# Attention's norm factor by one sum and one power on POOL, and the third block's sum moved ahead of clip

## The diff under test

The scale of 1/sqrt(D) goes into ScalarE's Square, so the sum over a head is already a mean of squares of the unscaled values. The factor of each unit (the scale of the quantized input and weight) is no longer multiplied in; in its place eps is divided once by the unit's square (`epsu`), and POOL does one add and one power where it did multiply, add, power, multiply. On VectorE the sum of block 2's squares now stands ahead of clip and round rather than behind them.

```diff
-                    dve.scalar_tensor_tensor(unit2[:, :], unit[:, :], 1 / D, unit[:, :], ALU.mult, ALU.mult)\
+                    dve.scalar_tensor_tensor(unit2[:, :], unit[:, :], 1 / EPS, unit[:, :], ALU.mult, ALU.mult)\
                         .then_inc(s["wscale_done"], 1)
+                    dve.wait_ge(s["wscale_done"], 2)
+                    dve.reciprocal(epsu[:, :], unit2[:, :]).then_inc(s["epsu_done"], 1)
...
-                        act.activation(sq[:, (r * NN + c) % 2, :], bk, ACT.Square).then_inc(s["sq_done"], 1)
+                        act.activation(sq[:, (r * NN + c) % 2, :], bk, ACT.Square, scale=SCALE).then_inc(s["sq_done"], 1)
...
                     pool.tensor_tensor(var[:, r % 2, c, :], ssq[:, r % 2, c, :],
-                                       unit2[:, j:j + 1].unsqueeze(2).to_broadcast(shape), ALU.mult)\
-                        .then_inc(s["pool_var"], 1)
+                                       epsu[:, j:j + 1].unsqueeze(2).to_broadcast(shape), ALU.add).then_inc(s["pool_var"], 1)
                     pool.wait_ge(s["pool_var"], e)
-                    pool.tensor_tensor(vareps[:, r % 2, c, :], var[:, r % 2, c, :],
-                                       epsc[:, 0:1].unsqueeze(2).to_broadcast(shape), ALU.add).then_inc(s["pool_ve"], 1)
-                    pool.wait_ge(s["pool_ve"], e)
-                    pool.tensor_tensor(root[:, r % 2, c, :], vareps[:, r % 2, c, :],
-                                       neghalf[:, 0:1].unsqueeze(2).to_broadcast(shape), ALU.pow).then_inc(s["pool_pw"], 1)
-                    pool.wait_ge(s["pool_pw"], e)
                     after(pool, "norm_done", NN * (N - 2) + (NN if q else 1))
-                    pool.tensor_tensor(rstd[:, r % 2, c, :], root[:, r % 2, c, :],
-                                       unit[:, j:j + 1].unsqueeze(2).to_broadcast(shape), ALU.mult)\
-                        .then_inc(s["rs_done"], 1)
+                    pool.tensor_tensor(rstd[:, r % 2, c, :], var[:, r % 2, c, :],
+                                       neghalf[:, 0:1].unsqueeze(2).to_broadcast(shape), ALU.pow).then_inc(s["rs_done"], 1)
...
-                run_slots(dve, [(1, dve_max), (1, dve_sub), (2, dve_norm(1)), (2, dve_norm(2)), (3, dve_squares(0)), (3, dve_squares(1)), (1, dve_sum), (1, dve_recip), (1, dve_prob), (-1, dve_cat), (-1, dve_clip), (-1, dve_round), (3, dve_squares(2)), (3, dve_norm(0)), (-2, dve_residual), (-2, dve_stats)], early)
+                run_slots(dve, [(1, dve_max), (1, dve_sub), (2, dve_norm(1)), (2, dve_norm(2)), (3, dve_squares(0)), (3, dve_squares(1)), (1, dve_sum), (1, dve_recip), (1, dve_prob), (-1, dve_cat), (3, dve_squares(2)), (-1, dve_clip), (-1, dve_round), (3, dve_norm(0)), (-2, dve_residual), (-2, dve_stats)], early)
```

More of the change, by code:

```diff
@@ L123, in build @@
         unit2 = sb("unit2", [P, 5], F32, attn)
+        epsu = sb("epsu", [P, 5], F32, attn)
         rsm = sb("rsm", [P, KP], F32, attn)
@@ L132, in build @@
                  "ptev_done pt_done cev_done pv_done catq_done x1_done po_done ssq_done sq_done exp_done rs_done "
-                 "mx_done sum_done rc_done clip_done pool_var pool_ve pool_pw ve3 rs3 rw_in zero_set xbuf_zero "
+                 "mx_done sum_done rc_done clip_done pool_var epsu_done ve3 rs3 rw_in zero_set xbuf_zero "
                  "iota_done a_done ones_set before_set mv3_done n3_done xT_done t3_done router_done both_done "
@@ L477, in build @@
             var = sb("var", [P, 2, NN, HC], F32, ph)
-            vareps = sb("vareps", [P, 2, NN, HC], F32, ph)
-            root = sb("root", [P, 2, NN, HC], F32, ph)
             rstd = sb("rstd", [P, 2, NN, HC], F32, ph)
```

## The program it belongs to

```python
def _ln(x, w, b):
    mu = jnp.mean(x, axis=-1, keepdims=True)
    var = jnp.mean(jnp.square(x - mu), axis=-1, keepdims=True)
    return (x - mu) * jax.lax.rsqrt(var + EPS) * w + b
...
q = _ln(_fp8_linear_pertensor(ln_out, wq, wq_scale, q_in_scale).reshape(b, s, g, hpg, d), qln_w, qln_b)
k = _ln(_fp8_linear_pertensor(ln_out, wk, wk_scale, k_in_scale).reshape(b, s, g, d), kln_w, kln_b)
v = _fp8_linear_pertensor(ln_out, wv, wv_scale, v_in_scale).reshape(b, s, g, d)
core = _gqa(q, k, v).reshape(b, s, nh * d)
...
cat = jnp.concatenate([core, xout], axis=-1)
catq = _div_clamp_fp8(cat, proj_smooth)
return jnp.einsum('bsi,oi->bso', catq, wproj) * (proj_in_scale * proj_w_scale)
```

## Where the time went without the edit

| | |
|---|---|
| median of 3 runs | 1207.64 us (1207.24 to 1207.7) |
| profiled execution | 1210.61 us, span 1208.9 us |
| PE busy | 1005.0 us (83%) |
| DVE busy | 834.9 us (69%) |
| ACT busy | 716.6 us (59%) |
| POOL busy | 415.1 us (34%) |
| granted TensorE clock, mean | 0.935 of full speed |

### Its profile

How to read it: one execution, slowest core, us unless ns; L and a number is a source line. 1 busy time by engine, 2 the same in 40 slices (tenths; PEclk the granted TensorE clock), 3 DMA queues, 4 the chain that set the end, 5 groups by cost and what they waited for, 6 DMA issues and landing times. The chain is left out here.

```text
span 1208.9 us, 23540 instructions
## 1 busy us (share of the span) xinstructions
PE 1005.0 (83%) x7206; PEld 695.4 (58%) x7207; DVE 834.9 (69%) x1592; ACT 716.6 (59%) x1223; POOL 415.1 (34%) x657
## 2 busy tenths in 40 slices
PE   2548999999999999999999995895269969999980
PEld 1535666766676667666666664652025536666650
DVE  6657888888888888888888887782036634444444
ACT  5967777777777777777777772651025524444540
POOL 3014444444444444444444442047720002111120
PEclk9879999999999999999999998697569979999996
DMA  9334101010101000101010101342222232000006
GB/s 277 54 88 153 36 18 36 17 35 17 35 17 35 17 35 17 35 17 35 17 35 17 31 4 54 105 126 84 70 66 93 69 105 93 27 30 26 26 26 217
DMA packets 31201, 69.34 MB, mean 57 GB/s; under 512 B 5216, under 2 KB 15200, under 8 KB 30784
## 3 DMA queue, kind: packets, MB, share of 16 engines
q1 hardware_dynamic: 23712, 52.25, 13.1%
q0 software_dynamic: 6304, 14.57, 4.5%
q10 hardware_dynamic: 1152, 2.10, 0.5%
HBM read 57.60 MB, written 16.55 MB: 61 GB/s over the span
## 5 line engine op out<-in xcount | busy, mean ns | idle before, releaser
L758 POOL TENSOR_TENSOR root<-vareps,neghalf 128x4 f32<-128x4 f32 (+1 forms) x128 | 169.2, 1322 | 10.0
L751 POOL TENSOR_TENSOR var<-ssq,unit 128x4 f32<-128x4 f32 (+1 forms) x128 | 50.2, 392 | 315.0 <-DVE ssq L663 315.0
L547 PE MATMUL b_pj<-w_hi,xq 128*128 128x512 f16 x384 | 146.9, 382 | 6.3 <-PEq L158 6.3
L563 PE MATMUL b_tr<-ident,nrm 128*128 128x128 f32 x768 | 120.5, 279 | 36.2 <-ACT qT L633 17.0
L547 PE MATMUL b_pj<-w_lo,xq 128*128 128x512 f16 x384 | 146.8, 382 | 0.0
L663 DVE TENSOR_REDUCE ssq<-sq 128x4 f32<-128x512 f32 x192 | 128.4, 681 | 15.3 <-ACT sq L615 15.2
L674 DVE TENSOR_TENSOR nrm<-raw,rstd 128x512 f32<-128x512 f32 x192 | 126.5, 686 | 16.5 <-POOL rstd L762 14.6
L573 PEld LDWEIGHTS b_sc<-kT,qT 128*128 128x128 f32 x1024 | 124.3, 192 | 9.3 <-ACT qT L633 0.3
L563 PEld LDWEIGHTS b_tr<-ident,nrm 128*128 128x128 f32 x768 | 85.4, 145 | 73.7 <-DVE nrm L674 43.1
L1330 POOL DMA_INDIRECT ybuf<-xg,goes x39 | 37.5, 962 | 258.6 <-ACT xg L1431 258.6
L573 PE MATMUL b_sc<-kT,qT 128*128 128x64 f32 x1024 | 121.3, 272 | 0.0
(11 more groups left out here) (262 smaller groups left out, 2400.2 us busy)
## 6 DMA issues: line engine op xcount, KB each, us to landing
nst<-in_ffw SPq DMA_DIRECT2D x30, 512.0 KB, 3.3
wload<-in_ffw SPq DMA_DIRECT2D x30, 512.0 KB
xbuf<-zero SPq DMA_DIRECT2D x39, 128.0 KB, 1.7
xg<-xbuf SPq DMA_DIRECT2D x9, 512.0 KB, 3.9
back<-ybuf SPq DMA_DIRECT2D x8, 512.0 KB, 7.7
w<-in_w_all POOLq DMA_DIRECT2D x12, 256.0 KB, 9.2
x_sb<-in_x SPq DMA_DIRECT2D x4, 512.0 KB, 6.8
cstage<-in_ctxT SPq DMA_DIRECT2D x1, 2048.0 KB, 9.4
```

The costliest lines, as they stand in the source:

```text
L547: last = pe.matmul(o, a[:, k, bass.ts(i, P)], w[:, k, at:at + BANK], start=(k == 0 and n_ == 0), stop=(k == KT - 1 and n_ == len(terms) - 1))
L563: last = pe.transpose(o, nrm[:, c, hd * P:(hd + 1) * P], ident[:, :])
L751: pool.tensor_tensor(var[:, r % 2, c, :], ssq[:, r % 2, c, :], unit2[:, j:j + 1].unsqueeze(2).to_broadcast(shape), ALU.mult)\
L758: pool.tensor_tensor(root[:, r % 2, c, :], vareps[:, r % 2, c, :], neghalf[:, 0:1].unsqueeze(2).to_broadcast(shape), ALU.pow).then_inc(s[" ...
```

## A guess before measuring

The prediction took attention's ring of hand-overs between TensorE, ScalarE and VectorE, 64 slots of about 10.3 us, as the bound. Plus 12 us for the late sum, minus 2 us regained, gave 1217 us, range 1201 to 1223.

## On the chip

Run time went up by 0.88%.

The changed kernel takes 1217.61 us (median of 8 runs, 1216.4 to 1221.33), against 1207.44 us for the kernel before in the same comparison: a ratio of 1.0088 (95% interval 1.0076 to 1.0100), so it is slower by 10.2 us. The profiled execution has a span of 1218.8 us at a mean granted TensorE clock of 0.935, the same clock as before.

A forecast was written before the change was run, and what follows sets the result against it.

The forecast's parts named there:

- The late sum delays clip, round, norm 0, residual, statistics and maximum: VectorE, slots with weight square and residual: the sum behind ScalarE's late square costs 0.8 us, 15 times, 12 us.
- In the other slots with a weight square the idle time ahead of the maximum takes the delay up: VectorE, weight-square slots without the residual: idle time before the maximum absorbs the delay, so no loss there.
- Norm 1's wait for POOL is worth little: Attention: most of the 14.6 us of waits gets no value, as ScalarE's queue sets the first query transpose's copy.
- About 2 us come back where TensorE was last: Attention: of norm 1's 14.6 us of waits for POOL, about 2 us are regained where TensorE was last.
- The way to the other side, norm 1 on the ring, 1195 us: Attention rival: norm 1 is on the ring, the released 14.6 us outweighs the late clip, 1195 us; chance of faster 0.22.
- 12 less 2: The forecast's sum over the attention: plus 12 us for the late sum, minus 2 us coming back.
- The forecast's slots of about 10.3 us: Attention: the forecast took it to run 64 slots of about 10.3 us each.

The follow-up runs named there:

- run 64: Not a run named in the text: 64 appears only as the number of attention slots and as the count x64 in profile rows.

## Looking back

### Why the prediction was right, and where a step was off

The time was forecast at 1217 us (1201 to 1223) and slower; measured were 1217.61 us against 1207.44 us. The main cause of the outcome is the order on VectorE: the sum of block 2's squares, put ahead of clip, waits for ScalarE, which squares a piece of the later weights first. In the slots with the residual this wait goes through to the row maximum of the scores, which the next exponential needs. With the order alone put into the kernel before, it took 1221.12 us against 1210.37 us (ratio 1.0096, interval 1.0073 to 1.0120); with the change complete but for the order, 1210.55 us (ratio 0.9991). With the whole change and the weight square moved behind the projections' squares and copies the loss was gone: 1207.82 us (ratio 0.9977), where the same move in the kernel before changed nothing (1211.03 us, ratio 1.0003).

Below, norm 1 is VectorE's multiplication of block 1 by POOL's factor, and the ring is the circle of hand-overs between the engines that sets the length of a slot. A slot is measured from the start of one maximum to the next; in the steady slots, which are those between the slot of the first residual and the last tile, this repeats to 0.02 us.

- *The late sum delays clip, round, norm 0, residual, statistics and maximum, by 0.8 us, 15 times: 12 us.* The mechanism is as forecast, and it is shown: VectorE idles 0.82 us ahead of the sum, and of the steady slots only the one with both weight square and residual grows. Both factors of the term were too large. The slot grew from 10.20 to 10.89 us, 0.69 us and not 0.80. The forecast took the sum's start as fixed at 611.90 us in the trace before, and moved all of clip and round behind it. But there the sum came 0.71 us after the start of its square (611.90 less 611.19), as round still held VectorE; without that it comes 0.62 us after (619.08 less 618.46). So 0.09 us of the 0.80 come back. And the traces have 14 such slots, not 15, as two of the 16 residuals come after the last weight square. The first of the 14 grew by only 0.50 us, and all together by 9.6 us.
- *In the other slots with a weight square the idle time ahead of the maximum takes the delay up.* Right: the wait for TensorE's scores there fell from 1.09 to 0.34 us and the slot stayed at 10.35 us.
- *Norm 1's wait for POOL is worth little, since the next thing TensorE needs is ScalarE's copy of the first query transpose, which has no idle time before it.* Right, and shown by the run without the reorder: the norm's wait for POOL fell from 14.6 to 2.3 us, all the steady slots kept their lengths (10.36, 10.27, 10.20 and 9.82 us), and TensorE's wait for the copies of the query transposes rose from 17.0 to 32.1 us. What told it beforehand was not the size of the wait but the row behind it on the other engine: a copy that starts with no idle time is set by its own engine's queue.
- *About 2 us come back where TensorE was last.* This step did not hold as it was put. In steady slots nothing comes back at all. Without the reorder the stretch from the first maximum to the last was 2.2 us shorter than before (635.11 against 637.33 us), all of it in the first and the last tile and the slot of the first residual. Most of it is the last distance, 7.74 us where it was 9.31. But 1.0 us of that is lost again up to the last residual, where 1.2 us are left (648.4 against 649.6 us). And the last distance is 7.74 us with the order alone too, so it is no mark of POOL's shorter chain. The measured ratio, 0.9991 with an interval from 0.9981 to 1.0002, is compatible with such a gain and does not prove it; the profiled spans, 1209.1 and 1208.9 us, do not show it.
- *The way to the other side, norm 1 on the ring, 1195 us.* Refuted by the same run: without the reorder the kernel took the time of before, within 0.2%.

That 12 less 2 and the measured 10.2 us agree so well is partly luck, as two misses balance: the late sum cost 9.6 us and not 12, and the 2 us did not come back in the steady slots. The forecast's slots of about 10.3 us last 10.16 us on average, on which nothing hangs. Where two kernels have the same slots, the distances of the slots, kind by kind, tell more than the total: 0.69 us in one slot of four.

### What to carry to other kernels

On an engine that goes through its list in order, a step may be moved forward only as far as its input is ready in every kind of slot; look at the slots with extra work on the engine that makes the input, one kind at a time, as a mean over all slots hides the one kind that pays. A wait that ends at a named engine is worth its length only if what follows is not held by another queue at the same moment: the row that starts "with no idle time" on the other engine is the one to look for. And when two edits are made together, time each alone: here one was worth nothing in the steady slots and the other cost 10 us, and with a third edit (the weight squares later) all three together measured slightly faster than before (1207.82 against 1210.37 us).

### What the runs showed of the hardware that was not expected

POOL's first step on 8 columns, an element-wise sum or product of the same shapes, lasts 581 ns on average before and 326 ns after, while the power on 8 columns takes 1636 ns before and 1755 ns after. These are POOL's groups with the shapes kept apart (busy, mean ns; idle before, releaser). Before:

```profile
L758 POOL TENSOR_TENSOR root<-vareps,neghalf 128x8 f32<-128x8 f32 x64 | 104.7, 1636 | 5.0
...
L751 POOL TENSOR_TENSOR var<-ssq,unit 128x8 f32<-128x8 f32 x64 | 37.2, 581 | 175.3 <-DVE ssq L663 175.3
```

After:

```profile
L756 POOL TENSOR_TENSOR rstd<-var,neghalf 128x8 f32<-128x8 f32 x64 | 112.3, 1755 | 8.4 <-POOL var L752 6.6
...
L752 POOL TENSOR_TENSOR var<-ssq,epsu 128x8 f32<-128x8 f32 x64 | 20.9, 326 | 215.2 <-DVE ssq L664 215.2
```

With the change but VectorE's old order the two are 577 and 1636 ns, so it is not the operation or the scaled square that changed them but what VectorE does at that moment. With the old order norm 0 (VectorE's multiplication of block 0) follows the sum and runs beside POOL's first step (in the kernel before, norm 0 from 612.50 to 613.18 us, POOL's step from 612.66 to 613.24). With the new order clip and round do, and norm 0 meets the power. Norm 0 reads two tensors from SBUF. The Trainium skill, "SBUF — State Buffer", section "Who interferes with whom", says that a VectorE instruction with two SBUF inputs contends with a GpSimd instruction that reads SBUF, and that the later one is blocked until the first is done. The trace agrees for POOL's first step in the old order: it starts behind norm 0 and ends just after it. It does not agree for the power in the new order: the power starts at 620.31 us and lasts 1.74 us, norm 0 starts 0.16 us into it, keeps its 0.69 us and is over long before the power ends, and the power is longer by only about 0.1 us. None of this had a part in the outcome: with the whole change and the weight squares later, POOL's two steps last 0.31 and 1.74 us as in the changed kernel, and the loss is gone.

What stays open: why the residual's slot is 10.14 us and not 10.20 with the early sum and the late weight square, and what shortens the first and the last tile. With the weight squares later in both kernels the changed one is 3.2 us faster (1207.82 against 1211.03 us, with ratios of 0.9965 to 0.9988 and 0.9992 to 1.0013 to the same kernel before), so a small gain is there; which of the two edits gives it, no run here shows.
